# Who issues the shift copies, and in which order the prologue of a relative-position attention layer runs

## The edit

SyncE issues all eight copies of every phase; phases 0 and 1 are copied singly, phases 2 and 3 together. In TensorE's prologue the raw scores of phases 1 to 4 stand between the transposes of x, the queries, the keys and the two first value products, which move out of step 0; three filler matmuls go. ScalarE and VectorE follow in that order, and VectorE evicts the relative-position and query banks ahead of its first statistics of x. In each step the scores come ahead of the raw bodies, and in step 13 the transpose for the second layer comes behind the value product.

```diff
-SINGLES = AHEAD - 1
-BY_SP = 5
+SINGLES = 2
...
             for k in range(SINGLES):
-                shift_pairs(k, 1, BY_SP)
+                shift_pairs(k, 1)
+            for k in range(SINGLES, AHEAD - 1, 2):
+                shift_pairs(k, 2)
...
             def raw_pair_out(k):
                 raw_out(2 * k)
                 raw_out(2 * k + 1)
-                if k < SINGLES:
-
-                    act.wait_ge(S["raw_out"], 2 * (k + 1))
-                    act.wait_ge(S["ends_out"], k + 1)
-                    for r in range(BY_SP, SPAN):
-                        shift_rows(act, k, 1, r)
...
+            raw_pair_out(0)
             deviations(1)
-            raw_pair_out(0)
+            raw_pair_out(1)
+            raw_pair_out(2)
+            raw_pair_out(3)
+            k_out(0, 0)
+            v_out(0)
+            raw_pair_out(4)
+            v_out(1)
 
             act.activation(table_try[:, :], eps_col[:, :], ACT.Exp)
-            raw_pair_out(1)
-            k_out(0, 0)
-            for k in range(2, AHEAD):
-                raw_pair_out(k)
             for k in range(PHASES + 1):
                 if k + AHEAD < PHASES:
                     raw_pair_out(k + AHEAD)
-                if k == 0:
-                    v_out(0)
-                    v_out(1)
...
+            rp_out(0)
+            qv_out(0)
             spreads(0)
-            rp_out(0)
             inverse(0)
-            qv_out(0)
+            ends_out(0)
             spreads(1)
             inverse(1)
-            ends_out(0)
             qv_out(1)
+            ends_out(1)
+            xT_out(0)
             rp_out(1)
-            xT_out(0)
+            ends_out(2)
             xT_out(1)
-            ends_out(1)
             qu_out(0)
-            ends_out(2)
             ends_out(3)
...
             make_qv(0)
             make_qv(1)
-            fill(FILLS[0], WARM)
...
             def scores_and_raws(k):
 
+                scores_ready(k)
+                score(2 * k, "score_even")
+                score(2 * k + 1, "score_odd")
                 if k + AHEAD < PHASES:
                     raw_ready(k + AHEAD)
                     raw_bodies(k + AHEAD)
-                scores_ready(k)
-                score(2 * k, "score_even")
-                score(2 * k + 1, "score_odd")
...
             raw_phase(0)
             make_rp(1)
+            raw_phase(1)
             pe.wait_ge(S["qv_out"], PAIR)
             turn_x(0)
+            raw_phase(2)
             pe.wait_ge(S["qv_out"], 2 * PAIR)
             turn_x(1)
-            raw_phase(1)
 
             pe.wait_ge(S["rp_out"], 2)
             make_qu(0)
+            raw_phase(3)
             make_k(0, 0)
-            for k in range(2, AHEAD):
-                raw_phase(k)
+
+            pe.wait_ge(S["qu_out"], PAIR)
+            make_v(0)
+            raw_phase(4)
+
+            pe.wait_ge(S["k_out"], 1)
+            make_v(1)
             for k in range(PHASES + 1):
                 if k < PHASES:
                     scores_and_raws(k)
                 if k == 0:
-                    make_v(0)
                     pe.wait_ge(S["ends_out"], AHEAD + 1)
                     make_qu(1)
-                    make_v(1)
...
-                if k == STEP_TURN1:
-
-                    pe.wait_ge(S["raw_out"], BLOCKS)
-                    turn1(0)
...
                 if k in VALUES_LAST:
                     values(STEP_VALUES.index(k))
+                if k == STEP_TURN1:
+
+                    pe.wait_ge(S["raw_out"], BLOCKS)
+                    turn1(0)
```

More of the change, by code:

```diff
@@ L289, in raw_room, with shift_rows @@
             return raw_sb[:, u % RAW_RING, :]
-        def shift_rows(queue, k, pairs, r):
+        def shift_rows(sp, k, pairs, r):
             at, to, skip = 2 * k % RAW_RING, 2 * k % BD_RING, SPAN - 1 - r
@@ L295, in shift_rows @@
             source, target = (a[r::SPAN, i:i + 2 * pairs, :].rearrange("p u n -> p (u n)") for a, i in ((raw_sb, at), (bd, to)))
-            queue.dma_start(target[:, 0:run], source[:, skip:skip + run]).then_inc(window_in[k % RINGS], 16)
+            sp.dma_start(target[:, 0:run], source[:, skip:skip + run]).then_inc(window_in[k % RINGS], 16)
         @block.sync
@@ L310, in _, with shift_pairs @@
             load_x(3)
-            def shift_pairs(k, pairs, rows):
+            def shift_pairs(k, pairs):
                 sp.wait_ge(S["raw_out"], 2 * (k + pairs))
@@ L317, in shift_pairs @@
                     sp.wait_ge(S["summed"], 2 * (k + pairs) - BD_RING)
-                for r in range(rows):
+                for r in range(SPAN):
                     shift_rows(sp, k, pairs, r)
@@ L330, in _ @@
                 if k % 2 == 0 and k + AHEAD < PHASES:
-                    shift_pairs(k + AHEAD - 1, 2, SPAN)
+                    shift_pairs(k + AHEAD - 1, 2)
                 if STEP_WEIGHTS <= k < STEP_WEIGHTS + B_PARTS:
```

## What the kernel has to compute

```python
def layer0_attention(w):                       # w = layernorm(x), B=4, L=512, H=16, d=8
    r = sin_rpe(L)                             # 1023 x 128
    q, k, v = heads(w @ Wq.T), heads(w @ Wk.T), heads(w @ Wv.T)
    rp = heads(r @ Wr.T)
    AC = einsum('bhid,bhjd->bhij', q + u_bias, k)
    BD = rel_shift(einsum('bhid,hjd->bhij', q + v_bias, rp))
    return softmax((AC + BD) / sqrt(d)) @ v
# x = x + layer0_attention(w) * silu(quantized_ffn(w)); then a second layer of
# attention (4 views), router and experts on the result, gated in the same way
```

## Where the time went without the edit

| what | value |
| --- | --- |
| median of 3 runs | 120.7 us (120.64 to 121.94) |
| profiled execution, its own time | 120.67 us |
| its span | 118.8 us on the slowest core, 117.7 to 118.8 us over the cores |
| TensorE busy | 102.6 us, 86% of the span |
| VectorE, ScalarE, GpSimd busy | 58.7, 57.4, 47.5 us |
| `bd<-raw_sb` copies of one phase | 20 on SyncE, 12 on ScalarE, 64.5 KB each |
| `bd<-raw_sb` copies of two phases | 48 on SyncE, 129.5 KB each |

### Its profile

One profiled execution on the slowest core, in us unless ns is written; L12 is line 12 of the kernel. 1 busy time (PEld: TensorE's weight loads), 2 busy tenths in 40 slices (PEclk: granted clock), 3 DMA queues, 4 the chain that ended last, 5 costly groups with the idle time before them and its releaser, 6 DMA issues.

```text
span 118.8 us, 3735 instructions; the slowest of 8 cores (117.7 to 118.8 us)
## 1 busy us (share of the span) xinstructions
PE 102.6 (86%) x1481; PEld 61.1 (51%) x1481; DVE 58.7 (49%) x218; ACT 57.4 (48%) x132; POOL 47.5 (40%) x80
## 2 busy tenths in 40 slices
PE   6999889426999998998999999999959989989860
PEld 2344333202574566855456785386445647566640
DVE  0055883040464174453637262546734275819963
ACT  4012335533335687693667684542433746543730
POOL 8223891028073994412404440444331342075200
PEclk9999999955579999999999999999999999986999
DMA  2899222444137238766785862580000000000001
GB/s 42 205 300 281 83 102 88 171 135 178 48 86 218 59 92 220 190 161 191 236 215 124 264 181 50 134 223 8 0 0 0 6 0 0 0 3 6 0 0 44
DMA packets 6564, 12.90 MB, mean 109 GB/s; under 512 B 1553, under 2 KB 4241, under 8 KB 5778
## 3 DMA queue, kind: packets, MB, share of 16 engines
q1 hardware_dynamic: 5874, 11.42, 33.9%
q10 hardware_dynamic: 672, 1.24, 3.3%
HBM read 4.04 MB, written 0.13 MB: 35 GB/s over the span
## 4 chain that ended last, share of the span: by engine, by line
PE 57%; DVE 13%; ACT 9%; DMA 7%; ACTq 5%; issue 5%; POOL 1%; SPq 1%; DVEq 0%
PE ps L1149 11%; PE ps L1091 10%; DMA x<-x_all 7%; PE ps L1163 7%; PE ps L1127 5%; ACTq L296 5%; PE ps L1050 5%; PE ps L1100 4%; ACT raw_sb L523 4%; PE ps L1056 4%; PE ps L1200 2%; ACT gated L606 2%; PE ps L1212 2%; DVE stats L701 1%; DVE xn L969 1%
## 5 line engine op out<-in xcount | busy, mean ns | idle before, releaser
L430 POOL TENSOR_SCALAR s_sb<-s_sb,s_max 128x512 f32<-128x512 f32 x32 | 21.9, 694 | 39.5 <-DVE s_max L792 39.5
L792 DVE CUSTOM_DVE_ANT_0 s_sb<-ps,bd 128x512 f32<-128x512 f32 x32 | 20.8, 689 | 10.9 <-PE ps L1127 10.9
L1091 PE MATMUL ps<-rp,qv 32*32 32x512 f32 x256 | 19.3, 659 | 5.7 <-ACT raw_sb L523 5.2
L523 ACT ACTIVATE raw_sb<-ps 128x512 f32<-128x512 f32 x32 | 17.3, 593 | 10.6 <-PE ps L1091 7.9
L542 ACT ACTIVATE prob<-ps 128x512 f32<-128x512 f32 x32 | 17.4, 595 | 9.3 <-PE ps L1149 9.1
L1149 PE MATMUL ps<-wa,s_sb 128*128 128x128 f32 x128 | 17.4, 277 | 1.6 <-DVE raw_sb L742 0.9
L742 DVE COPY raw_sb<-ps 128x16 f32<-128x16 f32 x16 | 2.8, 174 | 31.6 <-PE ps L1100 31.6
L1127 PE MATMUL ps<-keys,qu 32*32 32x512 f32 x256 | 18.3, 628 | 0.0
L1149 PEld LDWEIGHTS ps<-wa,s_sb 128*128 128x128 f32 x128 | 14.0, 141 | 6.0 <-issue 2.9
L1100 PEld LDWEIGHTS ps<-rp,qv 32*32 32x32 f32 x256 | 7.0, 112 | 10.5 <-issue 7.0
L1163 PE MATMUL ps<-prob,v_ext 128*32 128x128 f32 x256 | 8.5, 275 | 1.0 <-ACT prob L542 0.7
(11 more groups left out here) (147 smaller groups left out, 142.6 us busy)
## 6 DMA issues: line engine op xcount, KB each, us to landing
bd<-raw_sb SPq DMA_DIRECT2D x48, 129.5 KB, 2.8
bd<-raw_sb SPq DMA_DIRECT2D x20, 64.5 KB, 1.9
wb<-pack_b SPq DMA_DIRECT2D x4, 263.5 KB, 3.8
x<-x_all SPq DMA_DIRECT2D x4, 256.0 KB, 8.7
bd<-raw_sb ACTq DMA_DIRECT2D x12, 64.5 KB, 2.0
wi<-w_int SPq DMA_DIRECT2D x1, 576.0 KB, 8.4
wave<-waves ACTq DMA_DIRECT2D x1, 288.0 KB, 5.4
wa<-pack_a SPq DMA_DIRECT2D x1, 276.0 KB, 6.8
```

The costliest lines, as they stand in the source:

```text
L430: pool.tensor_scalar(s_sb[:, u % S_RING, :], s_sb[:, u % S_RING, :], -1.0, s_max[:, u % (2 * S_RING):u % (2 * S_RING) + 1], ALU.mult, ALU. ...
L523: act.activation(raw_room(u)[:, 0:L], B(RAW[u % 2]), ACT.Copy).then_inc(S["raw_out"], 1)
L792: dve.tensor_tensor_reduce(s_sb[:, u % S_RING, :], B(SCORE[u % 2]), bd_room(u), -1.0, BIG, ALU.add, ALU.min, s_max[:, u % (2 * S_RING):u % ...
L1091: ins = pe.matmul(B(RAW[u % 2])[rows_of(strip), :], qv[at, slot, columns_of(t, half, strip)], rp[at, slot, w:w + L], start=True, stop=True)
```

## Expected

ScalarE's queue was taken to bound the kernel up to about 36 us; 9 us gained against 2.5 to 3 left about 6, with 0.4 lost and 0.9 gained in steps, in all 6.5: 114.2 us, between 112.6 and 117.0.

## Timing with the edit

Run time went down by 6.3%.

| what | before | after |
| --- | --- | --- |
| median | 120.9 us | 113.56 us |
| ratio to before, 95% interval | 1 | 0.937 (0.930 to 0.944) |
| profiled execution, its span | 118.8 us | 111.4 us |
| step 1 begins, median of the 8 cores | 35.6 us | 28.4 us |

A forecast was written before the change was run, and what follows sets the result against it.

The forecast's parts named there:

- The price of the clock: Prologue, 26 to 35 us: some 7 us of half-clock TensorE work becomes 3.5 us.
- some 9 us of gain: Up to step 1: most of 5.2 us of waits, the half-clock saving and three filler matmuls go.
- new waits: Up to step 1: later batch normalisation, shared ScalarE evictions and step 1's wait for sums cost 2.5 to 3 us.
- Normalising later: Prologue: batch normalisation starts later behind two evictions on VectorE, part of the 2.5 to 3 us cost.
- ScalarE's shared evictions: Prologue: keys, values and relative scores still share ScalarE for eviction, part of the 2.5 to 3 us cost.
- Step 1 waited: Start of step 1: it waits for the sums of step 0, part of the 2.5 to 3 us cost.
- SyncE's copies: Shift copies: 24 instead of 20, expected about when needed, without a wait; late copies could give 122 us.
- The two small terms: Inside steps: scores ahead of bodies may cost 0.4 us; a transpose behind a value product gains 0.9 us.
- Scores ahead of bodies: Order in each step: may cost 0.4 us where the sums are late.
- The transpose moved in step 13: It waited 1.3 us for normalised rows; behind a value product of about 1 us, worth 0.9 us.

## Review

### Why the prediction was right in time and sign, and where two terms were off

**What was forecast.** 114.2 us (112.6 to 117.0), faster; measured 113.56 us. The mechanism forecast was that ScalarE's copies starve TensorE in the prologue, that the starving drops the clock, and that the change removes both. The gain was put at about 6 us up to step 1, minus 0.4 us for the order inside a step, plus 0.9 us for a transpose moved behind a value product.

**The main cause.** The change removes TensorE's waits in the prologue and, through that, a stretch at 1.2 GHz. In the kernel before, TensorE waited 5.2 us in three places for the evictions of raw scores (the relative scores before their shift), in two of them behind ScalarE's copies. After the first of these waits the clock fell, and from 24.0 to 34.3 us the granted clock was 0.50 (core 5). Afterwards those waits are 0.9 us and the clock is 1.00 through the same stretch; step 1 of the main loop begins at 28.62 instead of 35.92 us. These 7.3 us are nearly the whole gain: 118.8 us of span became 111.4.

**Neither half does it alone.** The forecast treated the copies and the new order as one package, which they are. With the copies alone moved to SyncE the kernel took 119.05 us, with the order alone changed 119.09 us, against 121.24 us of the kernel before beside them, and 113.56 with both. Two halves that give 2 us each, together 7.3: with both, the clock is held. Either half alone leaves waits (1.1 to 1.3 us for each eviction, or one of 1.7 to 1.8 us behind ScalarE's copies) after which most cores fell to half clock; with both it fell on no core of the traced execution. The clock is not all of the difference. On cores that held it, the time from the first raw scores to step 1 was 20.6 us in the old kernel, 18.1 with the copies moved, 20.1 with the order changed (one core only) and 16.5 with both: 2.5 and 0.5 us singly, 4.1 together. Moving the copies alone had been expected to give 114.3 to 116 us and to hold the clock; it did not, as raw scores in a row are bound by their own evictions: 3.6 us of waits stayed of 5.2. That ScalarE's queue binds the prologue was read rightly, but more of the waits came from its evictions than from its copies.

**The price of the clock.** It was put at 3.5 us, the half of 7 us of half-clock work. The work was read rightly, as the window of core 5 of the kernel before shows (6.84 us of TensorE):

```profile
24.00:34.30 10.30, 6.84 (x116) 3.95 (x104) 3.92 (x23) 3.25 (x6) 4.17 (x6) 0.50 0.33 113
```

But with filler matmuls (on zeros, read by nothing) in the gaps of the old kernel, six cores held the clock and needed 20.6 us from the first raw scores to step 1 instead of 23.1, so it was worth 2.5 us there, and 2.8 us when the same was done with the copies on SyncE (20.9 to 18.1). Behind the fillers TensorE still waited 0.4 to 1.1 us for each eviction, so at full clock part of the stretch is bound by evictions. At full clock the copies are worth 2.5 us (20.6 to 18.1) and the order, on top of that, 1.6 us (18.1 to 16.5). Clock, copies and order sum to the 6.6 us from 23.1 to 16.5; taken in another sequence the shares differ. The rest of the lead at step 1 is the earlier first raw scores (median 12.3 to 11.9 us). Filler matmuls went ahead of them and evictions moved up, but no run separates the two.

The Trainium skill, "TensorE: Matmul & The Clock Gate", section "HAM oscillation — how this bites in real kernels", describes a kernel whose short bursts of work between waits each start at the low clock, and advises a loop order that keeps TensorE warm. This case's trace agrees: between 22 and 26 us, with TensorE busy for 1.29 us, the clock fell (0.75 on average, then 0.50), and after the change, with TensorE busy for all 4.00 us, it stayed at 1.00.

**The terms that were mis-sized.** Up to step 1 the forecast set some 9 us of gain, 3.5 of them for the clock, against 2.5 to 3 us of new waits: about 6 us, so some 2.5 without the clock. Measured were 7.3 us, 4.8 of them beside the clock's 2.5. The new waits came to about 1.2 us. Normalising later did move the second batch of transposes from 16.38 to 18.01 us, but raw scores of phase 2 ran in that time, and no wait ahead of the transposes shows. ScalarE's shared evictions cost 0.9 us, already counted in the waits that remain. Step 1 waited 0.65 us for VectorE's additions, as was foreseen, and a query product 0.53 us for an eviction. The terms are no plain sum, since 3.5 of the 5.2 us of waits lay inside the low stretch. The clock was put too high and the new waits too high, and these misses have opposite signs in the time: that 114.2 came so near to 113.56 us is in part luck.

**SyncE's copies.** They were forecast to arrive without a wait. SyncE spent 17.48 us on the 24 copies, where it had spent 14.64 on 20, and no wait of VectorE for one of them shows in the trace. The Trainium skill, "DMA: Bandwidth & Descriptors", section "Issuing engines are not separate DMA queues", says that issuing from several engines saves only the issuing time, as the copies share the same DMA engines. The trace of the kernel before agrees: copies of one phase landed 1.9 us after issue from SyncE and 2.0 from ScalarE. What ScalarE lent was issuing time, 1.7 to 2.3 us for three copies, between evictions for which TensorE waited.

**The two small terms.** Scores ahead of bodies were put at 0.4 us lost. The lead fell from 7.30 us at step 1 to 6.68 at step 11; with the bodies put first again it stayed at 7.24, so the order costs about 0.5 us in the loop (48.44 to 48.62 us from step 1 to step 13 on the eight cores, against 47.93 to 48.07). It is shown by the traces alone, since that kernel's time (113.48 us) is not told apart from 113.56. The transpose moved in step 13 was put at 0.9 us gained; from step 13 to step 15 the kernel went from 10.81 to 10.17 us, 0.64 us, and by 0.6 us on every core. The value product that now fills the wait itself waits 0.82 us for its exponentials. The move was not undone by itself; that it is the cause of the 0.64 us is read from the trace.

### What to carry to other kernels

Look for the engine that is starved, find what its supplier's queue holds besides the evictions (issuing a copy is not counted as busy), and ask also whether the consumer has other work to put into the remaining wait. Where a lower granted clock follows the waits, price the clock separately, with fillers in the gaps: half measures gave 2 us each here, and both together 7.3. Read a kernel's lead step by step: a whole-kernel gain of 7.3 us held a loss of 0.6 and a gain of 0.6 that cancel in the time.

### What the runs showed of the hardware

The clock's fall was not the same on all cores of one program. With the copies on ScalarE and the new order, cores 1 and 3 both waited 1.71 us before the same matmuls; core 1 stayed at 1.00 and core 3 ran them at half clock, 1.96 instead of 1.09 us. With fillers in the old kernel six cores kept 1.00 and two did not (0.82 from 26 to 30 us on core 3, the slowest). The Trainium skill, "TensorE: Matmul & The Clock Gate", section "What's actually happening", says that the same kernel can measure different numbers of slow matmuls from run to run. Here a difference is seen between cores of one execution. A wait that is harmless on one core is therefore no proof for the others.
